# Feed-forward of a one-core transformer layer: Silu and its rounded copy made for pairs of units, VectorE's side work cut into smaller pieces and moved to units of their own

## The chip, the cores and the metric

The kernel runs on one core of one Trainium2 chip. The metric is the device time of one execution in microseconds (us). The kernel before took 795.21 us, the median of 3 runs (792.63 to 796.58).

## What is computed

One post-layernorm layer on x of 2 sequences x 1024 tokens x 128 features: attention with relative positions, then a mixture of 8 experts of which 2 count for a token. The change lies almost wholly in the second half:

```python
    x = _layernorm(x + attn(x))
    # X is that x
    gating = softmax(X @ Wg + bg)                       # 8 experts, the two largest count
    h1 = einsum('bsd,edh->bseh', X, W1) + b1            # 128 -> 256 for every expert
    h3 = einsum('bsd,edh->bseh', X, W3) + b3
    h = silu(h1 * h3)
    expert_outputs = einsum('bseh,eho->bseo', h, W2) + b2   # 256 -> 128
    mixed = sum over the two largest of gating * expert_outputs
    x = _layernorm(x + mixed @ Wf + bf)
```

`_layernorm` has no weights: (x - mean) / sqrt(var + 1e-5).

## The kernel before

The program has three stages: a prologue, the attention (up to about 605 us), and `ffn` (line 1178 on). In the attention the second sequence's last steps are not finished; `ffn` does them beside its own work.

**Units.** `ffn` computes all 8 experts for all tokens. It goes over 64 units (group g of 512 tokens, expert e, half c of the 256 hidden features), 16 units for each of 4 groups. Unit n = 16g + 2e + c. "Pair p" below means units 2p and 2p+1: one expert of one group.

**TensorE.** Each unit has two products of three 512-column matmuls each (`w_hi*x_hi`, `w_lo*x_hi`, `w_hi*x_lo`, lines 1460 to 1462), for W3 and then W1, into five PSUM banks in turn. After unit 2e + 5 of a group stands the down product of expert e (`down_entry`, line 1394): six matmuls, for each half `w2_hi*h_hi`, `w2_lo*h_hi`, `w2_hi*h_lo`. The b2 product (8 small matmuls) comes after unit 14 of each group; expert 4's down product is after unit 13, expert 5's after unit 15. The down products use two PSUM banks in turn: product k waits until VectorE has read product k-2 (`freed`, line 1253). One more bank (SIDE) serves the side work: transposes of the context (`CONTEXT_AT`), the output projection (`PROJECT_AT`), transposes of the normalised tokens (`TOKENS_AT`), the gate logits (`GATES_AT`), the transpose of the gate weights (`GWT_AT`, before unit 30) and the last product with Wf (`FINAL_AT`).

**ScalarE.** For unit n it makes `h3b` = W3 product + b3 (line 1544), then for unit n-1 `hf` = Silu(`hg`) in float32 (line 1525) and, for even units, `h_hi` = the same Silu rounded to float32r (line 1531).

**VectorE.** For unit n it makes `hg` = (W1 product + b1) * `h3b` (line 1649), one unit after each down product `gated` = product * gate weight (`weigh`, line 1625) and adds it to the group's sum (`accumulate`, line 1637); in odd units it rounds `hf` of unit n-2 to `h_hi` (`high`, line 1612). Its side work: the residual sum (1590), mean and variance (`norm_stats`, 1581 and 1584), the inverse roots by Newton steps in two parts of 6 instructions (`inverse_root`, lines 446 to 459; units 8 and 9, 45 and 46, 60 and 61), the ranks of the gates in five parts (`gate_part`, units 23, 25, 26, 27, 28), and the output sums with their statistics (`output_stats`, units 26, 42, 58). Each Newton instruction waits for the one before (`step`).

**GpSimd.** For each unit m in order `h_lo` = `hf` - `h_hi` (`low`, line 1335). Between them: the b2 matrices (`b2diag`, two for each of m = 2 to 5, behind a wait for the loads of b2), the final bias on x (`add_bf`, line 1339, m = 7 and 25), the normalisation (`normalised`, line 1342) of the second sequence's 8 tiles, one for each of m = 10 to 17 behind a wait for the root (`rr`), and the low part of the tokens (m = 18 and 22). What waits in this queue holds all `low` behind it.

**Order.** All engines run in program order and meet by semaphores only; every place named above is a constant of the program.

## Time and profile before

| | us |
|---|---|
| median of 3 runs | 795.21 |
| profiled execution | 793.42, its span 791.60 |
| TensorE busy over the span | 709.4 (90%) |
| VectorE busy | 635.1 (80%) |
| ScalarE busy | 519.1 (66%) |
| GpSimd busy | 501.9 (63%) |
| mean granted TensorE clock | 0.957 of full speed |

TensorE's matmuls overlap in the trace, so its busy time reads high and its idle stretches are what to look for. The idle time before an instruction stands in square brackets in the timeline, with what ended it. A stretch's granted clock is in the column PEclk of the stage table.

### The profile page before, as it was taken

How to read it: one execution, taken by the hardware profiler on the slowest of the kernel's cores; microseconds unless marked ns; L12 is line 12 of the kernel's file. 1: busy time of each engine (PE TensorE's matmuls, PEld its weight loads, DVE VectorE, ACT ScalarE, POOL GpSimd, SP SyncE). 2: the span in 40 equal slices, each digit the busy share in tenths (PEclk: the TensorE clock that was granted, in tenths of full speed). 3: DMA queues.
4: the chain of work that ended last, by engine and by line, in shares of the span. 5: the costliest groups of instructions: out<-in, count | busy, mean ns of one | idle time of the engine just before them, and what ended most of it. 6: DMA issues, size and time to landing. Idle time of an engine off the chain costs nothing. (4 is left out here: it accounts for less than half of the span.)

```text
span 791.6 us, 17273 instructions
## 1 busy us (share of the span) xinstructions
PE 709.4 (90%) x5327; PEld 478.5 (60%) x5390; DVE 635.1 (80%) x1589; ACT 519.1 (66%) x982; POOL 501.9 (63%) x761
## 2 busy tenths in 40 slices
PE   5528699999999999999999999999997889699993
PEld 3226466666666666666666566666544768587772
DVE  4744688888888888898889998878995797867977
ACT  4621377777777777777787678867676557456661
POOL 8555665776577657775676776777052588545583
PEclk9759799999999999999999999999999999889997
DMA  6568878877887788678877778766802600042000
GB/s 189 124 201 245 248 233 244 260 213 227 247 248 207 229 245 252 207 222 243 246 208 211 218 210 248 234 202 204 241 2 72 204 1 1 5 137 74 1 27 27
DMA packets 172089, 139.68 MB, mean 176 GB/s; under 512 B 13360, under 2 KB 158448, under 8 KB 172000
## 3 DMA queue, kind: packets, MB, share of 16 engines
q1 hardware_dynamic: 170336, 135.61, 58.0%
q0 software_dynamic: 1088, 2.83, 1.3%
q8 instruction: 46, 0.75, 0.4%
q14 instruction: 43, 0.35, 0.1%
q10 hardware_dynamic: 576, 0.13, 0.1%
HBM read 97.38 MB, written 40.89 MB: 175 GB/s over the span
## 5 line engine op out<-in xcount | busy, mean ns | idle before, releaser
L1000 ACT ACTIVATE probs<-tps 128x512 f32<-128x512 f32 x512 | 278.5, 597 | 119.8 <-PE tps L873 100.4
L1101 DVE TENSOR_REDUCE st<-nat 128x1 f32<-128x640 f32 (+1 forms) x256 | 218.3, 853 | 0.0
L1097 DVE CUSTOM_DVE_ANT_0 near<-nat,skew 128x384 f32<-128x384 f32 (+1 forms) x256 | 133.2, 520 | 79.8 <-PE nat L838 51.5
L790 POOL TENSOR_SCALAR fix<-cmask,raw 128x128 f32<-128x128 f32 x248 | 89.0, 380 | 154.9 <-ACT raw L1022 154.9
L825 PE MATMUL nat<-kst,qst 126*128 126x192 bf16 (+7 forms) x1056 | 156.1, 271 | 10.7 <-DMA pskew<-skew_ring 5.4
L794 POOL TENSOR_TENSOR raw<-raw,fix 128x1024 f32<-128x1024 f32 x62 | 146.9, 2369 | 5.2
L910 PE MATMUL pv<-probs,vst 128*32 128x512 f32 x1024 | 136.4, 605 | 4.9 <-ACT probs L1000 0.8
L873 PE MATMUL tps<-ident,near 128*128 128x128 f32 x704 | 129.9, 274 | 0.0
L1335 POOL TENSOR_TENSOR h_lo<-hf,h_hi 128x512 fp32r<-128x512 f32 x63 | 84.3, 1350 | 69.0 <-DVE h_hi L1612 56.5
L866 PE MATMUL tps<-qst,kst 128*128 128x512 bf16 (+3 forms) x449 | 123.1, 296 | 3.8 <-ACT probs L1000 1.0
L825 PEld LDWEIGHTS nat<-kst,qst 126*128 126x128 bf16 x1056 | 79.8, 98 | 62.1 <-issue 30.7
L1022 ACT ACTIVATE raw<-misc 128x512 f32<-128x512 f32 x122 | 73.2, 600 | 36.9 <-PE misc L945 31.9
L790 POOL TENSOR_SCALAR fix<-pmask,raw 128x128 f32<-128x128 f32 x248 | 87.6, 376 | 0.2 <-POOL raw L794 0.2
L873 PEld LDWEIGHTS tps<-ident,near 128*128 128x128 f32 x704 | 80.8, 141 | 11.0
L945 PEld LDWEIGHTS misc<-tab,rawqk 128*128 128x128 bf16 x488 | 32.6, 99 | 67.7 <-issue 57.4
L1649 DVE SCALAR_TENSOR_TENSOR hg<-pf,b,h3b 128x512 f32<-128x512 f32 x64 | 47.7, 746 | 31.4 <-ACT h3b L1544 23.7
L1146 DVE TENSOR_SCALAR near<-near,m_hat 128x384 f32<-128x384 f32 (+1 forms) x192 | 71.2, 415 | 0.1
L830 PE MATMUL nat<-ident,pskew 128*128 128x128 f32 x256 | 70.8, 277 | 0.0
L1544 ACT ACTIVATE h3b<-pf,b 128x512 f32<-128x512 f32 x64 | 43.9, 686 | 39.2 <-PE pf L1462 39.0
L945 PE MATMUL misc<-tab,rawqk 128*128 128x128 bf16 x488 | 48.6, 223 | 17.8 <-PEq L79 10.3
L866 PEld LDWEIGHTS tps<-qst,kst 128*128 128x128 bf16 x512 | 49.2, 97 | 21.0 <-ACT probs L1000 16.7
L1525 ACT ACTIVATE hf<-hg 128x512 f32<-128x512 f32 x64 | 40.1, 627 | 25.4 <-DVE hg L1649 18.6
(236 smaller groups left out, 1133.2 us busy)
## 6 DMA issues: line engine op xcount, KB each, us to landing
skew_ring<-raw SPq DMA_DIRECT2D x64, 512.0 KB, 4.0
skew<-skew_ring SPq DMA_DIRECT2D x32, 1024.0 KB, 6.1
pskew<-skew_ring SPq DMA_DIRECT2D x64, 512.0 KB, 6.3
probs<-gates_by_expert SPq DMA_DIRECT2D x4, 1536.0 KB, 9.3
kst<-kparts SPq DMA_DIRECT2D x32, 96.0 KB
skew_ring<-zeros SPq DMA_DIRECT2D x1, 2048.0 KB
kst<-kparts SPq DMA_DIRECT2D x32, 64.0 KB
raw<-in_L_ffn_W SPq DMA_DIRECT2D x2, 1024.0 KB, 11.3
```

Source lines behind the costliest of these rows:

```text
L790: last = nc.gpsimd.tensor_scalar(fix[:, t, :], mask[:], r[:, kind, t, col:col + 1], 0.0, ALU.mult, ALU.add)
L794: nc.gpsimd.tensor_tensor(r[:, kind], r[:, kind], fix[:], ALU.subtract).then_inc(rel_done, 1)
L825: nc.tensor.matmul(o[:, at:at + c1 - c0], q[0:M_ROW, t * P:(t + 1) * P], k[0:M_ROW, side, c0:c1], start=at // QH not in started, stop=Fals ...
L866: last = nc.tensor.matmul(o[:, c0 - h0:c1 - h0], k[0:T_ROWS, side, kt * P:(kt + 1) * P], q[0:T_ROWS, c0:c1], start=first, stop=False, skip ...
L873: last = nc.tensor.matmul(o[:, c - h0:c - h0 + P], G[:, qt, x0:x0 + P], ident[:], start=first, stop=True, is_transpose=True, skip_group_ch ...
L910: last = nc.tensor.matmul(pv[32 * j:32 * j + 32, :], vst[u % 2][:, 2 * g + j // 2, :], probs[:, 4 * g + j, :], start=g == 0, stop=g == 3)
L945: last = nc.tensor.matmul(bank[:, i * P:(i + 1) * P], lhs, tab[:, kind, u % H, :], start=True, stop=True)
L1000: nc.scalar.activation(probs[:, n, :], tps[n % 2][:], ACT.Exp, scale=SCALE).then_inc(exp_done, 1)
L1022: nc.scalar.activation(raw[u % 2][:, kind, 4 * half:4 * half + 4, :].rearrange("p t s -> p (t s)"), bank[:], ACT.Copy).then_inc(raw_copied, 1)
L1097: nc.vector.tensor_tensor_reduce(out=near[u % 2][:, t, x0:x1], in0=nat[t % 2][:, 0:hi - lo], in1=skew[u % 2][:, t, x0:x1], scale=1.0, scal ...
L1101: nc.vector.reduce_max(st[:, t, 1:2], nat[t % 2][:, hi - lo:T], AX_X).then_inc(far_done, 1)
L1335: nc.gpsimd.tensor_tensor(h_lo[:, m % HS, :], hf[m % HF][:], h_hi[:, m % HS, :], ALU.subtract).then_inc(lod, 1)
```

## The change

1. `hg`, `hf`, `h_hi`, `h_lo` become buffers of pairs: `hg` 2 units of 512 columns to 2 pairs of 1024, `hf` 3 units to 2 pairs, `h_hi` and `h_lo` 7 units to 3 pairs. ScalarE makes `h_hi` of a whole pair p (one instruction of 1024 columns) in unit 2p+2 and `hf` of the pair in unit 2p+3. VectorE's rounding (`high`) is gone. The last pair is made in single units.
2. TensorE's down product takes the four matmuls with `h_hi` first and the two with `h_lo` after them.
3. `accumulate` stands one unit later (two units after its down product), never in the same unit as more than one `weigh`.
4. The inverse roots are in four pieces of 3 instructions: in the attention at t = 1, 3, 5, 7 of one slot in place of t = 2 and 4, in `ffn` at units 9 to 12, 44 to 47 and 59 to 62.
5. The statistics stand in units of their own: residual 4 and 6, `stats_of` 5 and 7, `means_of` 6 and 8; outputs 33, 41, 56, their statistics one and their means two units later. The last products with Wf are at units 32, 40 and 55 in place of 25, 41 and 57.
6. Transposes of the context, projection and tokens move one unit forward. The gate parts move to units 24, 26, 27, 28, 29 (the exponential to 25); the transpose of their result stays before unit 30.
7. GpSimd: b2 matrices at m = 3 to 6, normalisation at m = 8 to 15, token low parts at m = 14 and 18, the final bias at 7 and 19, the output's normalisation from m = 46 (before 49).
8. The loads of Wf and bf stand before those of b2. The gates' scratch of the second sequence lies in the context's buffer.

```diff
@@ -442,21 +442,17 @@
-    def improve():
-        step(nc.vector.tensor_tensor(t2, y, y, ALU.mult))
-        step(nc.vector.scalar_tensor_tensor(out=t2, in0=t2, scalar=-0.5, in1=t1, op0=ALU.mult, op1=ALU.mult))
-
     if part == 0:
         step(nc.vector.tensor_scalar(t1, var, EPS, None, ALU.add))
         step(nc.vector.tensor_scalar(t2.bitcast(I32), t1.bitcast(I32), 1, None, ALU.arith_shift_right))
         step(nc.vector.tensor_scalar(y.bitcast(I32), t2.bitcast(I32), -1, 0x5f3759df, ALU.mult, ALU.add))
-        improve()
-        step(nc.vector.scalar_tensor_tensor(out=y, in0=t2, scalar=1.5, in1=y, op0=ALU.add, op1=ALU.mult))
-    if part == 1:
-        improve()
-        step(nc.vector.scalar_tensor_tensor(out=y, in0=t2, scalar=1.5, in1=y, op0=ALU.add, op1=ALU.mult))
-        improve()
-        nc.vector.scalar_tensor_tensor(out=out, in0=t2, scalar=1.5, in1=y, op0=ALU.add, op1=ALU.mult).then_inc(done, 1)
...
+    if part > 0:
+        step(nc.vector.tensor_tensor(t2, y, y, ALU.mult))
+        step(nc.vector.scalar_tensor_tensor(out=t2, in0=t2, scalar=-0.5, in1=t1, op0=ALU.mult, op1=ALU.mult))
+        if part < 3:
+            step(nc.vector.scalar_tensor_tensor(out=y, in0=t2, scalar=1.5, in1=y, op0=ALU.add, op1=ALU.mult))
+        else:
+            nc.vector.scalar_tensor_tensor(out=out, in0=t2, scalar=1.5, in1=y, op0=ALU.add, op1=ALU.mult).then_inc(done, 1)
@@ -1112,10 +1108,10 @@
...
-                    if s == ROOT_AT and t in (2, 4):
+                    if s == ROOT_AT and t % 2 == 1:
...
@@ -1180,7 +1176,7 @@
...
-    HS, HF = 7, 3
+    PAIRS = 3
...
-        hg = [sb(f"hg{i}", [P, QH]) for i in range(2)]
-        hf = [sb(f"hf{i}", [P, QH]) for i in range(HF)]
-        h_hi, h_lo = (sb(n, [P, HS, QH], F32R) for n in ("h_hi", "h_lo"))
+        hg = [sb(f"hg{i}", [P, 2, QH]) for i in range(2)]
+        hf = [sb(f"hf{i}", [P, 2, QH]) for i in range(2)]
+        h_hi, h_lo = (sb(n, [P, PAIRS, 2, QH], F32R) for n in ("h_hi", "h_lo"))
...
-        CONTEXT_AT = {2: 2, 3: 3}
-        PROJECT_AT = {4: 2, 6: 3}
-        ROOT_AT = 8
-        TOKENS_AT = {18: 2, 22: 3}
+        CONTEXT_AT = {1: 2, 2: 3}
+        PROJECT_AT = {3: 2, 5: 3}
+        RESIDUAL_AT = {4: 2, 6: 3}
+        STATS_AT, MEANS_AT = {5: 2, 7: 3}, {6: 2, 8: 3}
+        ROOT_AT = 9
+        TOKENS_AT = {17: 2, 21: 3}
+        NORM_M, LOW_M, BIAS_M = 8, {14: 2, 18: 3}, {7: 0, 19: 1}
         GATES_AT = 23
-        GATE_PARTS = {23: 0, 25: 1, 26: 2, 27: 3, 28: 4}
-        FINAL_AT, OUT_AT = PER_GROUP + 9, PER_GROUP + 10
-        ROOTS2_AT = {2: 45, 3: 60}
+        GATE_PARTS = {24: 0, 26: 1, 27: 2, 28: 3, 29: 4}
+        FINAL_AT = {32: 0, 40: 1, 55: 2}
+        OUT_AT, OUT_STATS_AT, OUT_MEANS_AT = ({n + i: g for n, g in FINAL_AT.items()} for i in (1, 2, 3))
+        ROOTS2_AT = {44: (0, 2), 59: (2, 3)}
+        OUT_M = 46
@@ -1309,11 +1319,11 @@

             gates_out(0)
             weights(0)
+            sp.dma_start(wf[:], a["L0_ffn_Wf"]).then_inc(wf_in, 16)
+            sp.dma_start(bf[:], a["L0_ffn_bf"].partition_broadcast(P)).then_inc(wf_in, 16)
             for e in range(NE):
                 sp.dma_start(b2rep[e * NT:(e + 1) * NT, :], a["L0_ffn_b2"][e].partition_broadcast(NT)).then_inc(b2_in, 16)
             weights(1)
-            sp.dma_start(wf[:], a["L0_ffn_Wf"]).then_inc(wf_in, 16)
-            sp.dma_start(bf[:], a["L0_ffn_bf"].partition_broadcast(P)).then_inc(wf_in, 16)
             gates_out(1)
             weights(2)
@@ ... GpSimd
+            def low(n):
+
+                wait_high(pool, n)
+                if n // 2 < LAST // 2:
+                    pool.wait_ge(hfd, n // 2 + 1)
+                else:
+                    pool.wait_ge(last_f, 1)
+                pair, c = n // 2, n % 2
+                nc.gpsimd.tensor_tensor(h_lo[:, pair % PAIRS, c, :], hf[pair % 2][:, c, :], h_hi[:, pair % PAIRS, c, :],
+                                        ALU.subtract).then_inc(lod, 1)

...
-                if m == 2:
+                if m == 3:
                     pool.wait_ge(b2_in, 16 * NE)
...
-                if m == 7:
+                if m in BIAS_M:
                     pool.wait_ge(wf_in, 32)
-                    add_bf(0)
-                if m == 10:
+                    if BIAS_M[m] == 1:
+                        pool.wait_ge(x1T, GROUPS - HALF_G)
+                    add_bf(BIAS_M[m])
+                if m == NORM_M:
                     pool.wait_ge(rr, 1)
-                if 10 <= m < 10 + NT:
-                    i = NT + m - 10
+                if NORM_M <= m < NORM_M + NT:
+                    i = NT + m - NORM_M
...
-                if m == GATES_AT + 2:
-                    pool.wait_ge(x1T, GROUPS - HALF_G)
-                    add_bf(1)
-                if m == ROOTS2_AT[2] + 4:
+                if m == OUT_M:
                     pool.wait_ge(rr2, 1)
...
@@ ... TensorE
-                    m = PER_GROUP * g + 2 * e
+                    pair = NE * g + e
+                    hi, lo = h_hi[:, pair % PAIRS], h_lo[:, pair % PAIRS]
                     for c in range(2):

-                        wait_high(pe, m + c)
-                        s = (m + c) % HS
-                        nc.tensor.matmul(o[:], w2_hi[:, e, c, :], h_hi[:, s, :], start=c == 0, stop=False)
-                        nc.tensor.matmul(o[:], w2_lo[:, e, c, :], h_hi[:, s, :], start=False, stop=False)
-                        if m + c < LAST:
-                            pe.wait_ge(lod, m + c + 1)
+                        wait_high(pe, 2 * pair + c)
+                        nc.tensor.matmul(o[:], w2_hi[:, e, c, :], hi[:, c, :], start=c == 0, stop=False)
+                        nc.tensor.matmul(o[:], w2_lo[:, e, c, :], hi[:, c, :], start=False, stop=False)
+                    for c in range(2):
+                        if 2 * pair + c < LAST:
+                            pe.wait_ge(lod, 2 * pair + c + 1)
                         else:
                             pe.wait_ge(lo_last, 1)
-                        last = nc.tensor.matmul(o[:], w2_hi[:, e, c, :], h_lo[:, s, :], start=False, stop=c == 1)
+                        last = nc.tensor.matmul(o[:], w2_hi[:, e, c, :], lo[:, c, :], start=False, stop=c == 1)
                 last.then_inc(down, 1)
...
@@ ... ScalarE
+            def silu_high(pair):
+
+                act.wait_ge(hgd, 2 * pair + 2)
+                reused(act, pair)
+                nc.scalar.activation(h_hi[:, pair % PAIRS], hg[pair % 2][:], ACT.Silu).then_inc(hid, 1)
+
+            def silu_full(pair):
+
+                if pair >= 2:
+                    act.wait_ge(lod, 2 * (pair - 1))
+                nc.scalar.activation(hf[pair % 2][:], hg[pair % 2][:], ACT.Silu).then_inc(hfd, 1)
+
...
-                if n >= 1:
-                    silu(n - 1)
-                if n == GATES_AT + 1:
+                if n >= 2 and c == 0:
+                    silu_high(n // 2 - 1)
+                if n >= 2 and c == 1:
+                    silu_full(n // 2 - 1)
+                if n == GATES_AT + 2:
                     act.wait_ge(glog, 1)
                     nc.scalar.activation(gate[:, NT:NTOK, :], logit[:, NT:NTOK, :], ACT.Exp).then_inc(gexp, 1)
-            silu(LAST)
+                if n == LAST:
@@ ... VectorE
-            def high(m):
-
-                v.wait_ge(hfd, m + 1)
-                if m >= HS:
-
-                    g, e, _ = units[m - HS]
-                    v.wait_ge(down, ENTRY[g, e] + 1)
-                nc.vector.tensor_copy(h_hi[:, m % HS, :], hf[m % HF][:]).then_inc(hi_dve, 1)

...
-                if n >= 2:
-                    if n % 2 == 0:
-                        v.wait_ge(hi_act, (n - 2) // 2 + 1)
-                    else:
-                        v.wait_ge(hfd, n - 1)
-                nc.vector.scalar_tensor_tensor(out=hg[n % 2][:], in0=ps[(2 * n + 1) % UP][:], scalar=b1[:, e, c:c + 1],
+                if n >= 4:
+                    v.wait_ge(hid, n // 2 - 1)
+                    v.wait_ge(hfd, n // 2 - 1)
+                nc.vector.scalar_tensor_tensor(out=hg[n // 2 % 2][:, c, :], in0=ps[(2 * n + 1) % UP][:], scalar=b1[:, e, c:c + 1],
                                                in1=h3b[n % 2][:], op0=ALU.add, op1=ALU.mult).then_inc(hgd, 1)
...
-                due = [k] if k < len(entries) and entries[k][2] + 1 == n else []
-                if len(entries) > k + 1 and entries[k + 1][2] + 1 == n:
-                    due.append(k + 1)
-                for j in due:
-                    weigh(j)
-                if n >= 2 and n % 2 == 1:
-                    high(n - 2)
-                for j in due:
-                    accumulate(j)
-                k += len(due)
-                if n in PROJECT_AT:
-                    residual(PROJECT_AT[n])
-                if n - 1 in PROJECT_AT:
-                    v.wait_ge(yadd, PROJECT_AT[n - 1] - HALF_G + 1)
-                    norm_stats(PROJECT_AT[n - 1], rs)
-                if ROOT_AT <= n < ROOT_AT + 2:
+                if k < len(entries) and entries[k][2] + 1 == n:
+                    weigh(k)
+                    k += 1
+                if added_up < len(entries) and entries[added_up][2] + 2 == n:
+                    accumulate(added_up)
+                    added_up += 1
+                if n in RESIDUAL_AT:
+                    residual(RESIDUAL_AT[n])
+                if n in STATS_AT:
+                    v.wait_ge(yadd, STATS_AT[n] - HALF_G + 1)
+                    stats_of(STATS_AT[n])
+                if n in MEANS_AT:
+                    means_of(MEANS_AT[n], 4 * (MEANS_AT[n] - HALF_G + 1), rs)
+                if ROOT_AT <= n < ROOT_AT + 4:

                     v.wait_ge(rs, 2)
                     inverse_root(nc, step, nw, mv[:, NT:NTOK, 1], rstd[:, NT:NTOK], rr, n - ROOT_AT)
-                if n == GATES_AT:
...
+                if n in OUT_AT:
+                    output(OUT_AT[n], SIDE)
+                if n in OUT_STATS_AT:
+                    v.wait_ge(fy, OUT_STATS_AT[n] + 1)
+                    stats_of(OUT_STATS_AT[n])
+                if n in OUT_MEANS_AT:
+                    means_of(OUT_MEANS_AT[n], NT + 4 * (OUT_MEANS_AT[n] + 1), rs2)
+                for at, (g0, g1) in ROOTS2_AT.items():
+                    if at <= n < at + 4:
+                        tiles = slice(4 * g0, 4 * g1)
+                        v.wait_ge(rs2, g1)
                         inverse_root(nc, step, nw, mv[:, tiles, 1], rstd[:, tiles], rr2, n - at)
-            high(LAST)
...
+            for j in range(added_up, len(entries) - 1):
+                if j >= k:
+                    weigh(j)
+                accumulate(j)
+            pair = LAST // 2
+            v.wait_ge(last_hi, 2)
+            v.wait_ge(last_f, 2)
+            nc.vector.tensor_tensor(h_lo[:, pair % PAIRS, 1, :], hf[pair % 2][:, 1, :], h_hi[:, pair % PAIRS, 1, :], ALU.subtract)\
                 .then_inc(lo_last, 1)
-            for j in range(k, len(entries)):
-                weigh(j)
-                accumulate(j)
-            output_stats(GROUPS - 1, 1)
+            weigh(len(entries) - 1)
+            accumulate(len(entries) - 1)
+            output(GROUPS - 1, 1)
+            v.wait_ge(fy, GROUPS)
+            stats_of(GROUPS - 1)
+            means_of(GROUPS - 1, NT + 4 * GROUPS, rs2)
             v.wait_ge(rt2, 1)
             i = NTOK - 4
             step(nc.vector.reciprocal(rstd[:, i:NTOK], rstd[:, i:NTOK]))
```

## Rows read from the trace of the kernel before

**Rows 1.** Stage table: busy us (instructions) of each engine, PEclk, DMA share, GB/s
```profile
605.50:643.40 37.90, 33.18 (x139) 26.02 (x140) 29.77 (x60) 21.73 (x38) 18.57 (x20) 0.91 0.49 144
643.40:680.50 37.10, 37.10 (x180) 30.20 (x178) 29.54 (x49) 26.55 (x45) 29.64 (x25) 1.00 0.00 1
680.50:698.00 17.50, 11.37 (x34) 7.97 (x33) 12.22 (x24) 5.56 (x10) 8.64 (x6) 0.71 0.34 106
```

**Rows 2.** TensorE's waits, 605 to 785: engine, line, waited for: total us, times, longest
```profile
PE pf L1414 <- DVE gated L1625: 6.4, 3, 3.7
PE pf L1449 <- DVE gwx L487: 4.3, 1, 4.3
PE pf L1420 <- POOL h_lo L1335: 3.0, 2, 2.0
PE pf L1460 <- DVE hg L1649: 2.6, 1, 2.6
PE pf L1428 <- DVE raw L1637: 2.1, 1, 2.1
```

**Rows 3.** Groups by line, 585 to 780: names, shapes xcount | busy, mean ns | idle before
```profile
L1335 POOL TENSOR_TENSOR h_lo<-hf,h_hi 128x512 fp32r<-128x512 f32 x63 | 84.3, 1350 | 69.0 <-DVE h_hi L1612 56.5 <-ACT h_hi L1531 12.4
L1649 DVE SCALAR_TENSOR_TENSOR hg<-pf,b,h3b 128x512 f32<-128x512 f32 x64 | 47.7, 746 | 31.4 <-ACT h3b L1544 23.7 <-PE pf L1462 7.2
L1544 ACT ACTIVATE h3b<-pf,b 128x512 f32<-128x512 f32 x64 | 43.9, 686 | 39.2 <-PE pf L1462 39.0
L1525 ACT ACTIVATE hf<-hg 128x512 f32<-128x512 f32 x64 | 40.1, 627 | 25.4 <-DVE hg L1649 18.6 <-POOL h_lo L1335 6.6
...
L1637 DVE TENSOR_TENSOR raw<-gated,raw 128x512 f32<-128x512 f32 x25 | 20.7, 827 | 2.3
...
L1625 DVE TENSOR_TENSOR gated<-pf,probs 128x512 f32<-128x512 f32 x26 | 17.7, 681 | 0.0
L1612 DVE CAST h_hi<-hf 128x512 fp32r<-128x512 f32 x32 | 17.7, 553 | 0.0
...
L1342 POOL TENSOR_SCALAR xb<-raw,mv,rstd 128x128 f32<-128x128 f32 x8 | 7.5, 934 | 0.0
```

**Rows 4.** Groups of ScalarE by shape, whole span: its one form of 1024 columns
```profile
L345 ACT ACTIVATE probs<-rest 128x1024 bf16<-128x1024 f32 x5 | 5.3, 1053 | 5.1 <-DVE rest L393 5.1
```

**Rows 5.** Timeline of TensorE: starts of two down products, and one b2 product
```profile
738.88 0.39 PE L1414 MATMUL pf<-h_hi,w_hi 128*128 128x512 f32 x1
...
743.08 0.39 PE L1414 MATMUL pf<-h_hi,w_hi 128*128 128x512 f32 x1
...
768.00 1.16 PE L1404 MATMUL pf<-gwT,b2diag 64*128 64x128 f32 x8
```

**Rows 6.** Timeline of TensorE: two matmuls in a row behind its wait at 636
```profile
640.15 0.63 PE L1462 MATMUL pf<-x_lo,tab 128*128 128x512 f32 x1
640.58 0.63 PE L1460 MATMUL pf<-x_hi,rawqk 128*128 128x512 f32 x1
```

**Rows 7.** Timeline of GpSimd: its wait for b2's loads, and the final bias
```profile
622.44 0.86 POOL L1352 TENSOR_SCALAR b2diag<-b2rep,tile_mask 64x128 f32<-64x128 f32 x2 [4.03 <-DMA b2rep<-in_L_ffn_b]
...
634.56 2.38 POOL L1339 TENSOR_TENSOR xb<-xb,bf 128x1024 f32<-128x1024 f32 x1
```

**Rows 8.** Timeline of VectorE: two root instructions beside that bias
```profile
634.66 2.30 DVE L446 TENSOR_TENSOR nw<-nw 128x8 f32<-128x8 f32 x1
636.99 1.18 DVE L447 SCALAR_TENSOR_TENSOR nw<-nw 128x8 f32<-128x8 f32 x1
```

**Rows 9.** Timeline of VectorE in the gates: `hg` of unit 26, and the result
```profile
675.79 0.75 DVE L1649 SCALAR_TENSOR_TENSOR hg<-pf,b,h3b 128x512 f32<-128x512 f32 x1 [0.49 <-PE pf L1462]
...
688.40 0.27 DVE L487 TENSOR_TENSOR gwx<-gate,rank 128x64 f32<-128x64 f32 x1
```

**Rows 10.** Timeline of TensorE: the last matmul of unit 63
```profile
770.36 0.40 PE L1462 MATMUL pf<-x_lo,rawqk 128*128 128x512 f32 x1
```

**Rows 11.** Timeline of VectorE: the last addition to a group's sum
```profile
783.23 0.69 DVE L1637 TENSOR_TENSOR raw<-gated,raw 128x512 f32<-128x512 f32 x1
```

More of the change, by code:

```diff
@@ L1207, in ffn @@
         gates = dict((n, keep[n]) for n in ("logit", "gate", "gmax", "rank", "gwx", "later"))
-        gates["beats"] = sb("beats", [P, NT, NE, NE])
-        gates["ties"] = sb("ties", [P, NT, NE, NE])
+        pairs = keep["ctx"][:, 0:NT, :].rearrange("p t d -> p (t d)").rearrange("p (a t e f) -> p a t e f", a=2, t=NT, e=NE)
+        gates["beats"], gates["ties"] = pairs[:, 0], pairs[:, 1]
         gate, gwx = keep["gate"], keep["gwx"]
@@ L1577, in step, with stats_of, means_of @@
                 v.wait_ge(dv, count[0])
-            def norm_stats(g, done):
+            def stats_of(g):
                 for i in range(4 * g, 4 * g + 4):
-                    last = nc.vector.bn_stats(stats[:, i, :], y[:, i, :])
-                step(last)
+                    nc.vector.bn_stats(stats[:, i, :], y[:, i, :]).then_inc(st_done, 1)
+            def means_of(g, count, done):
+                v.wait_ge(st_done, count)
                 for i in range(4 * g, 4 * g + 4):
@@ L1592, in residual, with output @@
                                         ALU.add).then_inc(yadd, 1)
-            def output_stats(g, bank):
+            def output(g, bank):
                 v.wait_ge(fin, g + 1)
@@ L1688, in _ @@
                         v.wait_ge(gexp, 1)
-                    gate_part(nc, step, gates, 1, GATE_PARTS[n], glog if n == GATES_AT else gwd)
-                if n > OUT_AT - 1 and n % PER_GROUP == OUT_AT % PER_GROUP:
-                    output_stats(n // PER_GROUP - 1, SIDE)
-                for g2, at in ROOTS2_AT.items():
-                    if at <= n < at + 2:
-                        tiles = slice(0, NT) if g2 == HALF_G else slice(4 * g2 - 4, 4 * g2)
-                        v.wait_ge(rs2, g2)
-                        inverse_root(nc, step, nw, mv[:, tiles, 1], rstd[:, tiles], rr2, n - at)
@@ L1697, in _ @@
-            high(LAST)
-            v.wait_ge(hi_dve, len(units) // 2)
-            nc.vector.tensor_tensor(h_lo[:, LAST % HS, :], hf[LAST % HF][:], h_hi[:, LAST % HS, :], ALU.subtract)\
-                .then_inc(lo_last, 1)
-            for j in range(k, len(entries)):
-                weigh(j)
-                accumulate(j)
-            output_stats(GROUPS - 1, 1)
+                    gate_part(nc, step, gates, 1, GATE_PARTS[n], glog if GATE_PARTS[n] == 0 else gwd)
+                if n in OUT_AT:
+                    output(OUT_AT[n], SIDE)
```

67 lines of the change are left out of this document (34 added, 33 removed).

## The prediction, written before the changed kernel was run

> **What bounds the kernel now.** I read the stage table first. From 643.4 to 680.5 TensorE is busy all the time at full clock [rows 1]: there the feed-forward can't get faster by anything this change does, since it removes no matmul. Two down products in that steady state start 743.08 - 738.88 = 4.20 us apart [rows 5]; this is the period of a pair of units, 18 matmuls of 0.233 us. In the stretches 605.5 to 643.4 and 680.5 to 698 TensorE is not full and its granted clock is 0.91 and 0.71 [rows 1]. So the price of all side work is the list of TensorE's waits [rows 2]: 6.4 us for a down bank that VectorE has not read (1.9 at 732, 3.7 at 770, 0.8 in the tail), 4.3 for the gates, 3.0 for `h_lo`, 2.6 for `hg`, 2.1 for the last sum. The wait for `hg` is followed by matmuls that start 0.43 us apart in place of 0.233 [rows 6]: a long wait is paid a second time, by the lower clock (1.2 in place of 2.4 GHz) of the matmuls behind it.
>
> **A pair's cycle after the change**, from TensorE's start of unit 2q: up products 0 to 1.40 and 1.40 to 2.80, down product of pair q-2 from 2.80 to 4.20. ScalarE: a 512-column instruction takes 0.63 to 0.69 us [rows 3], one of 1024 columns 1.05 [rows 4]. Two `h3b` and two of 1024 are 1.37 + 2.11 = 3.5 us of 4.20; before, 1.37 + 3 x 0.63 = 3.3. It has room. `hf` of pair q-2 is ready at about 0; GpSimd's two `h_lo` of 1.3 us [rows 3] end at 2.6, and TensorE wants the second at 2.80 + 5 x 0.233 = 3.96: **margin 1.3 us**. VectorE loses 32 roundings of 0.55 us, 17.7 in all [rows 3]; two `hg`, one product, one sum are 1.49 + 0.68 + 0.83 = 3.0 of 4.20. In the steady state nobody reaches TensorE, so these parts are worth 0 by themselves, and their worth is in the places below. Reordering the matmuls of the down product costs nothing and gives `h_lo` 0.5 us more, which is in the margin.
>
> **The places, one by one** (minus is time saved, against the profiled execution).
>
> *Start-up, +0.8.* The second projection moves to unit 5 and needs SIDE, which VectorE frees by `residual` in its unit 4, behind the splits of W2. By my count that is at 616.9, and TensorE is there at 615.6: 1.3 us of wait, of which the early places of the transposes give back about 0.5. Bounds 0 and 1.3.
>
> *The wait for b2's loads, -3.6.* GpSimd sat 4.03 us until 622.44 [rows 7] in front of `low(3)`, and TensorE 2.0 us behind it [rows 2]; 8 slow matmuls then cost 8 x 0.2 = 1.6. The wait now stands behind `low(3)`, and the next `h_lo` wanted is that of pair 2, in unit 9, at about 627.0: 622.44 + 0.86 + 1.3 = 624.6. The loads of Wf and bf are now ahead of b2's in SP's queue, 128 KB more and some 1.4 us of issue; `low(5)` (two more b2 matrices and 1.3 us later, 626.6) then has 0.6 us of room, so between 0 and 0.8 us of wait comes back. I take 0.
>
> *First root and normalisation, +3.4: the place that decides.* Before, in the root's second half, one instruction of 0.17 us took 2.30 us, as long as the bias addition on GpSimd beside it, the next took 1.18 [rows 7, 8]; `hg` came late, 2.6 us of wait and 8 x 0.2 = 1.6 of slow clock, 4.2 in all. This is gone in that form: a piece of 3 instructions stands between two `hg`. But `rr` now comes with unit 12 in place of 9, while GpSimd asks for it behind `low(8)` in place of `low(10)`. Behind this wait stands `low(9)`, the second half of pair 4, whose down product is at unit 13. GpSimd does `low(8)` at the start of unit 12's cycle. With no instruction held, VectorE finishes unit 12 (`hg`, product, last piece) at 1.6 + 0.75 + 0.7 + 0.55 = 3.6 in that cycle; the first tile takes 0.93 [rows 3] and `low(9)` 1.3, so `h_lo` is there at 5.9 to 6.2, and TensorE wanted it at 3.96: wait 2.2. With the second piece (unit 10) falling on the bias addition (m = 7, by my count 631.0 to 633.4) its instructions are held as in rows 8, by 2.1 and 1.0: wait 2.2 + 3.1 = 5.3. I take 5.3, as the same two jobs meet as before, with 2.3 of slow clock: 7.6 - 4.2 = +3.4. Lower bound 2.2 + 1.6 - 4.2 = -0.4; upper, with the first piece held too and a longer slow stretch, +6.
>
> *Units 16 to 19, +2.1.* The sum of b2's product moves from unit 15 to 16, and down product 6 (after unit 17) wants its bank. In the cycle of unit 16 VectorE has `hg` until 2.3, a product until 3.0, this sum until 3.7; TensorE is there at 2.8 (+0.35 by the transposes): 0.6. And at m = 14 one `low` pair now carries two tiles and the token low part: 2 x 1.3 + 2 x 0.93 + 1.4 = 5.9 us in a cycle of 4.20, margin 1.3, with GpSimd already behind by the eight tiles (2 x (1.3 + 0.93) = 4.5 a cycle): about 1.5. Bounds 0 and 2.5.
>
> *Gates, -0.9.* From unit 26's `hg` to the result took 688.67 - 675.79 = 12.9 us [rows 9], and TensorE waited 4.3 for it before unit 30. VectorE now has on this way, by its own instructions: unit 26: 0.7 + 0.7 + 0.9; unit 27: 0.7 + 0.7 + 1.4; unit 28: 0.7 + 0.7 + 1.9; unit 29: 0.7 + 0.8 + 1.4: 11.3 us. The output sum with its statistics (2.0) and the roundings left it, a further `hg` and sum came in. -1.6. The last product of group 0 (0.8 us of TensorE) no longer lies in front of that wait: +0.8, so -0.8; with 0.1 of smaller waits, -0.9. Bounds -2 and +2 (the exponential with its table loads now stands between 1024-column instructions).
>
> *Second root, -0.6.* Before 1.9 + 0.4. Pieces of about 1.3 us (0.55 and the holds) in units 44 to 47 bring VectorE to 0.7 + 0.7 + 1.3 = 2.7 us a unit, 5.4 a pair, 1.2 over the cycle, twice (less 1.1 for the b2 product [rows 5]); up to 3 us behind costs nothing by itself, but down product 6 of group 2 wants the b2 sum of unit 48, 0.9 late without any lag. I take 1.7; bounds 0.9 and 2.8.
>
> *Tail, -3.0.* Before, unit 63's up product ended at 770.7 and the last sum at 783.92 [rows 10, 11], 13.2 us, of which 3.7 are the wait at 770. After: `hg(63)` at 0.9, two sums by 2.3, down product 6 to 4.1 (its `h_lo` are ready at 3.7), the product and sum of 5, product of 6 at 5.1, its sum 6.0, the last `h_lo` on VectorE 7.5 with one hold, down product 7 at 8.0, sum at 9.5. That is 3.7 less. VectorE enters with a lag of 1 to 2 us, since pieces stand in units 59 to 62: 0.7 comes back. Bounds -5 and -1.
>
> *Attention, 0.* The same 12 root instructions at other t; GpSimd needs the result in the next slot. Bounds -1 and +1.
>
> **Sum:** 0.8 - 3.6 + 3.4 + 2.1 - 0.9 - 0.6 - 3.0 = -1.8. The span becomes 789.8, the profiled execution's own time 793.4 - 1.8 = 791.6. The median before is 1.8 above that execution, so I give 795.2 - 1.8 = 793.4, rounded down to 793.2.
>
> **A rule beside the rows.** A root instruction of 8 columns, with two inputs in SBUF, lasted as long as GpSimd's instruction beside it [rows 7, 8], while `hg`, with one input in PSUM, keeps its 0.75 us on average over the stage [rows 3]. The Trainium skill (SBUF — State Buffer, section "SBUF: two separate sides") says that the port pair which both engines share is locked for a whole instruction, and that VectorE takes part in this when it has two SBUF inputs or runs in a two-port mode. The trace agrees: 2.30 us beside an instruction of 2.38. It speaks against cutting roots into pieces for its own sake, as each of the 12 instructions takes the lock alone wherever it stands. If each of the first piece's met a new GpSimd instruction too, the sum by the rule would be 2 us higher, +0.2.
>
> **Rivals.**
> - *The root is not held* (chance 0.28). The bias addition falls between two pieces, the wait for `low(9)` is 2.2, GpSimd is less behind at m = 14. -1.8 - 3.8 - 1.0 = -6.6: 788.6, down to 785 if the tail gives its 5. For it: a piece is 0.55 us long and VectorE has 1.2 us free in each cycle. Against it: rows 7 and 8 show the same meeting, and the pieces sit in four units in a row.
> - *The `h_lo` of every pair comes late* (chance 0.16, the one on the slower side). ScalarE, then GpSimd, now start a pair's remainder only when both halves are through; the margin is 1.3 us. If the chain is more than 1.3 us longer than I count (a port hold of 1 us on `low`, `hf` pushed behind a late `h3b`), TensorE waits in each of some 29 pairs. 0.3 us over the margin costs 29 x 0.3 = 8.7: 802. For it: under the tiles the cycle of GpSimd is 4.5 against 4.20. Against it: `low` has no rounding beside it now, and no hold on it is in the steady rows.
> - *The change gives nothing*: each wait removed comes back at its new place, with the slow clock behind it (chance 0.16): 795.
>
> **How the numbers follow.** Forecast, 0.40: 793.2, own range 790 to 797. The range of all: 785 takes in the short root with most of its tail, 800 most of the late remainders; about 2 in 10 stay outside. 0.5%, about what can be told from no change, is 4 us: faster (below 791.2) is the first rival and a tenth of the forecast's own spread with better tails, 0.28 + 0.08 = 0.36; slower (above 799.2) 0.16, with 0.02 from the first root at its upper end: 0.18; the rest 0.46.
>
> **What would show it.** The steady pair still 4.20 us. GpSimd's wait for b2 with no TensorE wait behind it. One new wait of 2 to 6 us of a matmul with `h_lo` at unit 13, with GpSimd idle for VectorE's last root instruction, and a granted clock below 1 behind it. A wait under 1 us in unit 17's place and at 49. The gates' wait still 4 to 6 us. No wait for a down bank at 770, and 9 to 10.5 us from unit 63 to the last sum. If TensorE waits for `h_lo` in the steady cycles, the second rival holds. The forecast is wrong if the wait at unit 13 is missing.

## The result and the profile after

The changed kernel takes 797.75 us (median of 20 runs, 793.22 to 799.23), the kernel before, beside it on the same chip, 791.95 (789.55 to 796.6, 20 runs): **ratio 1.0059, 95% interval 1.0041 to 1.0076**, 0.6% slower, 4.7 us (the medians differ by 5.8). The forecast was 793.2, a gain of 2 against the 795.2 of the kernel before at that time. The time lies inside the range of all (785 to 800), 0.75 above the forecast's own (790 to 797), and by the ratio on the slower side, to which it gave 0.18. The profiled execution took 797.62, its span 795.5 against 791.6. The attention ended 1.75 us earlier in this execution (unit 0 at 603.78 in place of 605.53), so the feed-forward stage is 5.65 us longer, close to what the timed runs say. The attention itself may have gained: unit 0 started at 605.5 and 606.1 in the two profiled kernels whose attention has its root in two parts (before, and the pairs alone below), at 600.3 to 605.0 in the ten with four pieces. With one or two executions of each kernel this isn't shown; the forecast took a gain of 0 there, at most 1.

The head of the page (busy time, share, instructions):

```profile
PE 714.6 (90%) x5390; PEld 477.9 (60%) x5390; DVE 626.3 (79%) x1557; ACT 526.3 (66%) x952; POOL 504.0 (63%) x761
```

The stage table, with the same three stretches as [rows 1], here from unit 0 at 603.8:

```profile
603.80:641.80 38.00, 30.36 (x140) 24.02 (x141) 29.27 (x56) 22.78 (x31) 20.77 (x21) 0.97 0.44 144
641.80:682.00 40.20, 38.99 (x166) 30.96 (x165) 22.30 (x33) 27.03 (x35) 28.63 (x24) 0.90 0.00 1
682.00:701.00 19.00, 11.85 (x37) 8.66 (x36) 12.18 (x17) 6.79 (x10) 6.43 (x5) 0.64 0.25 85
```

The second stretch, at full clock and without an idle TensorE before, now has 0.90: the slow clock behind the first root's wait falls into it. TensorE's waits of the feed-forward, to hold against [rows 2]:

```profile
PE pf L1435 <- POOL h_lo L1349: 6.4, 3, 4.5
PE pf L1464 <- DVE gwx L483: 6.2, 1, 6.2
PE pf L1428 <- DVE raw L1655: 4.1, 3, 2.4
PE pf L1428 <- DVE gated L1643: 2.5, 2, 1.8
PE pf L1475 <- DVE hg L1665: 2.4, 1, 2.4
PE pf L1443 <- DVE raw L1655: 1.6, 1, 1.6
```

The waits for a down bank went from 6.4 to 4.1 + 2.5, the gates' from 4.3 to 6.2, `h_lo` from 3.0 to 6.4, and `hg` is at 2.4 (2.6 before). The groups that answer to [rows 3, 4]:

```profile
L1349 POOL TENSOR_TENSOR h_lo<-hf,h_hi 128x512 fp32r<-128x512 f32 x63 | 87.4, 1402 | 67.4 <-ACT hf L1543 67.4
...
L1543 ACT ACTIVATE hf<-hg 128x1024 f32<-128x1024 f32 x31 | 32.7, 1055 | 0.0
L1537 ACT ACTIVATE h_hi<-hg 128x1024 fp32r<-128x1024 f32 x31 | 32.6, 1052 | 3.1 <-DVE hg L1665 3.1
...
L1655 DVE TENSOR_TENSOR raw<-gated,raw 128x512 f32<-128x512 f32 x28 | 27.3, 977 | 0.3
```

The roundings left VectorE as planned, and ScalarE's 1024 columns take the 1.05 us that were counted. Two things are new. GpSimd waits for ScalarE alone; before, it waited for VectorE in most cases (56.5 us `<-DVE h_hi`). And VectorE's sum went from 827 to 977 ns.

**Where the 5.65 us are.** By the start of TensorE's first matmul of a unit, place by place, with the forecast beside it:

| stretch | before | after | difference | forecast |
|---|---|---|---|---|
| unit 0 to 12: start-up, wait for b2 | 29.46 | 26.18 | -3.3 | -2.8 |
| 12 to 16: first root, normalisation | 13.94 | 20.93 | +7.0 | +3.4 |
| 16 to 20 | 8.82 | 10.59 | +1.8 | +2.1 |
| 24 to 33: gates | 31.00 | 31.93 | +0.9 | -0.9 |
| 33 to 50: second root | 40.88 | 41.30 | +0.4 | -0.6 |
| 60 to the end: tail | 29.42 | 28.27 | -1.15 | -3.0 |

A plus is time lost. The stretches between (20 to 24, 50 to 60) agree to 0.05 us; the steady pair still takes 4.20.

The place that decides, in the timelines. VectorE, the first piece of the root:

```profile
626.00 1.27 DVE L446 TENSOR_SCALAR nw<-mv 128x8 f32<-128x8 f32 x1
627.30 5.53 DVE L447 TENSOR_SCALAR nw<-nw 128x8 int32<-128x8 int32 x1
632.86 0.17 DVE L448 TENSOR_SCALAR nw<-nw 128x8 int32<-128x8 int32 x1
...
638.48 0.17 DVE L455 SCALAR_TENSOR_TENSOR rstd<-nw 128x8 f32<-128x8 f32 x1
```

GpSimd beside it:

```profile
627.22 0.72 POOL L1367 TENSOR_SCALAR b2diag<-b2rep,tile_mask 64x128 f32<-64x128 f32 x2
627.91 1.29 POOL L1349 TENSOR_TENSOR h_lo<-hf,h_hi 128x512 fp32r<-128x512 f32 x1
629.17 2.40 POOL L1354 TENSOR_TENSOR xb<-xb,bf 128x1024 f32<-128x1024 f32 x1
631.54 1.25 POOL L1349 TENSOR_TENSOR h_lo<-hf,h_hi 128x512 fp32r<-128x512 f32 x1
638.76 0.79 POOL L1357 TENSOR_SCALAR xb<-raw,mv,rstd 128x128 f32<-128x128 f32 x1 [5.96 <-DVE rstd L455]
```

TensorE:

```profile
633.88 0.50 PE L1475 MATMUL pf<-x_hi,tab 128*128 128x512 f32 x1 [2.36 <-DVE hg L1665]
...
641.19 0.80 PE L1435 MATMUL pf<-h_lo,w_hi 128*128 128x512 f32 x1 [4.50 <-POOL h_lo L1349]
```

An instruction whose own time is 0.17 us lasts 5.53, to the very end of GpSimd's stretch without a gap (632.8), over five of its instructions (two b2 matrices, `low`, the bias, `low`). "Held" below means this: the time beyond an instruction's own, spent beside GpSimd's work. Everything of VectorE is late behind it: `hg`, for which TensorE waits 2.36, and the root, for which GpSimd waits 5.96 in front of the first tile, with `low(9)` behind that tile and TensorE's 4.50 behind `low(9)`. The units that follow run at the lower clock until about 649.6. Without waits units 12 to 16 take 1.4 + 2.8 + 5.5 = 9.7 us (the first two steps from the combined kernel below, the last from before's 5.49), so the place holds 11.2 us in excess now: 2.4 + 4.5 of waits and 4.3 for the slow clock. Before it held 4.2.

### The profile page after: what moved, and what is told of

Read it like the earlier page. It is cut to its first block and busy times, and to the rows that moved or that the text cites. A ratio compares the mean times of both kernels' runs of the same rounds, so it can differ in the third digit from the quotient of the medians.

```text
span 795.5 us, 17270 instructions
## 1 busy us (share of the span) xinstructions
PE 714.6 (90%) x5390; PEld 477.9 (60%) x5390; DVE 626.3 (79%) x1557; ACT 526.3 (66%) x952; POOL 504.0 (63%) x761
## 5 line engine op out<-in xcount | busy, mean ns | idle before, releaser
L862 PE MATMUL tps<-qst,kst 128*128 128x512 bf16 (+3 forms) x512 | 141.8, 306 | 1.8 <-ACT probs L996 1.0
L1349 POOL TENSOR_TENSOR h_lo<-hf,h_hi 128x512 fp32r<-128x512 f32 x63 | 87.4, 1402 | 67.4 <-ACT hf L1543 67.4
L834 PE MATMUL nat<-swap,pskew 128*128 128x128 f32 x192 | 52.1, 272 | 0.0
```

What stands on the lines that cost most here:

```text
L862: last = nc.tensor.matmul(o[:, c0 - h0:c1 - h0], k[0:T_ROWS, side, kt * P:(kt + 1) * P], q[0:T_ROWS, c0:c1], start=first, stop=False, skip ...
L1349: nc.gpsimd.tensor_tensor(h_lo[:, pair % PAIRS, c, :], hf[pair % 2][:, c, :], h_hi[:, pair % PAIRS, c, :], ALU.subtract).then_inc(lod, 1)
```

## The experiments

**The theory** after this result: the holds that GpSimd's unbroken work puts on VectorE, and the position of the normalisation in GpSimd's queue, cost the first root's place its 7 us; gates and tail are further places of the same kind. **The rivals:** the pairs themselves (ScalarE, `hf`) are the loss; or the two waits at unit 13 are one lag, and mending either cause gives all. The first four kernels ran beside a before of 791.65 (31 runs), the next four beside 792.48 (29), the last two beside 794.05 (19); so ratios are to be compared, and the changed kernel's is 1.0059. The last two (the gate weights' second run, and the last experiment) ran on another chip than the eight before them. "Feed-forward" is from unit 0 to the end of the span in the profiled execution: 186.1 before, 191.7 changed.

**The normalisation asked for two units later, as before:**

```diff
-        TOKENS_AT = {17: 2, 21: 3}
-        NORM_M, LOW_M, BIAS_M = 8, {14: 2, 18: 3}, {7: 0, 19: 1}
+        TOKENS_AT = {18: 2, 22: 3}
+        NORM_M, LOW_M, BIAS_M = 10, {15: 2, 19: 3}, {7: 0, 20: 1}
```

> The changed kernel with GpSimd's normalisation started at m = 10 as before (it was 8), so that low(9) no longer stands behind the wait for the first root; the token transposes go back to units 18 and 22, their low parts to m = 15 and 19, the bias to m = 20. Theory (the wait for rr in front of low(9) is the larger part of the loss): the 4.5 us wait for h_lo at unit 13 and most of the slow clock behind it go, the 2.4 us wait for hg stays: 6 to 8 us faster than the changed kernel. Rival (the hold of VectorE's root instruction by GpSimd is the whole loss, the wait only shows it): the wait for hg stays and grows, at most 2 us gained.

Measured 791.54, ratio 0.9991 (0.9962 to 1.0020), 0.7% or 5.4 us less than the changed kernel; feed-forward 184.4, 7.3 less. Of the 7.3, 5.8 lie in units 12 to 16 (15.1 in place of 20.9). Another 2.2 lie in units 24 to 33, where the edit does nothing: the wait for the gates is 6.2 in both, but it is followed by 3.9 us at half clock here and by 8.7 in the changed kernel. So 5.8 is the edit's size, and the timed runs agree. The wait for `h_lo` at unit 13 is gone, although VectorE was held even longer:

```profile
625.90 6.74 DVE L447 TENSOR_SCALAR nw<-nw 128x8 int32<-128x8 int32 x1
```

TensorE waited 3.6 for `hg` and only that. So the queue position adds a second wait to the late root's first, and taking it back wins back the loss against before, within the interval.

**The first root in two parts, the last piece two units earlier:**

```diff
-                if ROOT_AT <= n < ROOT_AT + 4:
+                if ROOT_AT <= n < ROOT_AT + 2:
...
-                    inverse_root(nc, step, nw, mv[:, NT:NTOK, 1], rstd[:, NT:NTOK], rr, n - ROOT_AT)
+                    for piece in range(2):
+                        inverse_root(nc, step, nw, mv[:, NT:NTOK, 1], rstd[:, NT:NTOK], rr, 2 * (n - ROOT_AT) + piece)
```

> The changed kernel with the first root of the feed-forward in two parts of 6 instructions at units 9 and 10 in place of four pieces at 9 to 12. Theory (the root comes too late for low(9)): rr comes about two units of VectorE earlier (3 us), the 4.5 us wait for h_lo shrinks to 1 to 2: 3 to 5 us faster. Rival (small pieces are what keeps hg in time): the hg wait of 2.4 us grows by as much, no gain.

Measured 791.28, ratio 0.9991 (0.9975 to 1.0006), feed-forward 184.6. It mends the same place from the other end: no wait for `h_lo` at unit 13, 2.9 for `hg`, and the shift held 5.49 still (start-up lost 1.2 us more at SIDE in this execution, 2.03 in place of 0.8; as in the kernel above, 2.4 less in units 24 to 33 is the clock behind the same wait). Spreading the root over four units without moving the one who asks for it costs what the queue position costs.

**The final bias of the first tokens taken out of this stretch:**

```diff
-        NORM_M, LOW_M, BIAS_M = 8, {14: 2, 18: 3}, {7: 0, 19: 1}
+        NORM_M, LOW_M, BIAS_M = 8, {14: 2, 18: 3}, {22: 0, 19: 1}
```

> The changed kernel with the 2.4 us bias addition of GpSimd moved from m = 7 to m = 22, away from the first root. In the changed kernel one root instruction of 0.17 us took 5.5 us, as long as four GpSimd instructions in a row with this addition among them. Theory (that hold makes hg late by 2.4 us and rr late by as much again): the hold falls to 1.3 us or less, the wait for hg goes, the wait for h_lo shrinks to about 2: 4 to 8 us faster. Rival (only the order of rr and low(9) counts): the wait for h_lo stays at 4, under 2 us gained.

Measured 793.98, ratio 1.0023 (1.0002 to 1.0044), feed-forward 188.7, 3.0 less. With a gap in GpSimd's work the hold ends early and `hg` is in time, while `h_lo` is still late by 3.9, where about 2 was expected:

```profile
626.37 1.26 DVE L446 TENSOR_SCALAR nw<-mv 128x8 f32<-128x8 f32 x1
627.66 1.93 DVE L447 TENSOR_SCALAR nw<-nw 128x8 int32<-128x8 int32 x1
```

The hold is therefore worth 3 us here (units 12 to 16 take 17.8 in place of 20.9) and the place of the normalisation 5.8.

**The transpose of the gate weights two units later, twice** (the second run because the profiled execution and the others of the first differed):

```diff
-        GWT_AT = {0: 0, 30: 1}
+        GWT_AT = {0: 0, 32: 1}
```

> The changed kernel with the transpose of the second sequence's gate weights before unit 32 in place of 30. Theory (the 6.2 us wait before unit 30 is only there because the transpose stands before VectorE can have finished the ranks): that wait and the slow clock behind it (about 4 us) go, 7 to 10 us faster. Rival (the loads of the gate weights, which start behind it, then come too late for group 2): a new wait of VectorE's gated product near unit 38 takes it back, under 3 us gained.

> The kernel of e4 once more, since its profiled execution (786.2) and its other ones (median 793.9) differ. If e4's profile showed what all executions do, with an attention that happened to start the feed-forward early (600.3), then this profile has unit 0 at 603 to 605, a feed-forward of 183 to 185 us behind it and 789 to 791, and the median would have to be 790. If the feed-forward itself comes out in two ways, with the gate wait moved or not, this profile shows a feed-forward of 187 to 190 us and 793 to 794, with waits that e4's profile did not have between units 29 and 50.

First: 793.94, ratio 1.0028 (1.0009 to 1.0046), but the profiled execution 786.24, the lowest by 6 us. Second: 794.36, ratio 1.0008 (0.9987 to 1.0029), profiled 794.77. The gates' wait of 6.2 is gone, and 3.27 us of a wait for a down bank come at unit 31: by the two ratios some 0.3 to 0.5% gained against the changed kernel, less than the 7 to 10 us expected; the new wait came at unit 31 and not near 38. The two profiled executions have the same waits, to 0.05 us, up to unit 31; still units 14 to 16 took 7.27 us in the first and 9.27 in the second. In the stage table (column PEclk) the 4.48 wait ends at 637.8 in the first and 641.4 in the second:

```profile
638.00:642.00 4.00, 4.00 (x11) 2.87 (x12) 0.75 (x2) 1.63 (x2) 4.00 (x5) 0.50 0.00 0
642.00:646.00 4.00, 4.00 (x20) 3.31 (x19) 1.95 (x3) 1.64 (x2) 1.01 (x2) 0.95 0.02 4
```

```profile
642.00:646.00 4.00, 4.00 (x13) 2.97 (x12) 1.14 (x2) 1.63 (x2) 4.00 (x5) 0.50 0.00 0
646.00:650.00 4.00, 4.00 (x12) 3.10 (x12) 0.50 (x2) 1.62 (x2) 0.17 (x1) 0.50 0.02 4
```

The same wait is followed by 4.6 us at half clock in the one and 9.0 in the other. The two ran on different chips, but that isn't the reason: the kernel with the later roots in two parts (below) does the same up to unit 29, ran on the first one's chip, and took 9.05 us in units 14 to 16 behind a wait of 4.49. That makes 2.0 of the 4.8 us by which the two feed-forwards (183.9 and 188.7) differ; another 1.6 follow between units 30 and 33 and 1.2 behind unit 60, and the attention ended 3.6 earlier in the first. So one profiled execution of this kernel can't size an edit to better than some 4 us; the expectation that the feed-forward itself comes out in two ways was right, but not by other waits.

**The kernel before with the pairs alone** (parts 1 and 2 of the change, and the gates' scratch in the context's buffer, from part 8; the sums, roots and all other side work at before's places, so no short diff):

> The kernel before with the pairs alone: ScalarE's Silu and rounded copy for pairs, no rounding on VectorE, the h_hi matmuls of a down product first; roots, statistics, gate parts, normalisation, final products and loads stand where they stood before, in the attention too. Theory (pairs are worth nothing by themselves and the loss is the schedule's): the feed-forward within 2 us of the kernel before, and about 5 us faster than the changed kernel; the waits for b2's loads and for the first root's hg are there as before. Rival (later h_lo costs in many pairs): several waits of TensorE for h_lo, 4 us or more slower than the kernel before.

Measured 790.78, ratio 0.9961 (0.9938 to 0.9984), feed-forward 184.7 (1.4 less than before). The pairs alone gain, so they are not the cause of the loss. Place by place, 2.1 are gained up to unit 16, 1.2 lost in units 20 to 24 and 2.0 in 24 to 33, and 2.7 gained behind unit 60. The wait for b2's loads, expected to stay, is 0.18 at TensorE (2.0 before); TensorE reached unit 7 1.3 us later here, of which 1.1 went in unit 0, so what took it away isn't shown. But the pairs bring holds at both places with them, the first root and the gates. At the old places of the side work VectorE shows:

```profile
629.37 5.14 DVE L448 TENSOR_SCALAR nw<-nw 128x8 int32<-128x8 int32 x1
...
678.28 1.75 DVE L473 TENSOR_TENSOR ctx<-gate 128x512 f32<-128x512 f32 x1
679.95 1.77 DVE L474 TENSOR_TENSOR ctx<-gate 128x512 f32<-128x512 f32 x1
```

and GpSimd beside the latter two (of the gates' ranks):

```profile
677.76 5.12 POOL L1350 TENSOR_TENSOR h_lo<-hf,h_hi 128x512 fp32r<-128x512 f32 x3
```

Before, the same two instructions took 0.69 us each (677.85 to 679.14), with GpSimd idle from 676.57, since its next `low` waited for VectorE's own rounding:

```profile
682.30 1.58 POOL L1335 TENSOR_TENSOR h_lo<-hf,h_hi 128x512 fp32r<-128x512 f32 x1 [5.73 <-DVE h_hi L1612]
```

The wait for the gates is 6.3 in this kernel and was 4.3 before, with the gate parts in the same units.

**The b2 matrices four at m = 3 and 4:**

```diff
-                if 3 <= m < 7:
-                    for i in (2 * m - 6, 2 * m - 5):
+                if 3 <= m < 5:
+                    for i in range(4 * m - 12, 4 * m - 8):
```

> The changed kernel with the b2 matrices made four at a time at m = 3 and 4 in place of two at m = 3 to 6. In all kernels so far that have the late root, its second instruction (the integer shift) began just behind the first b2 matrix of m = 6 and was held over that matrix and all GpSimd instructions in a row behind it (5.5 us; 1.9 us where the bias was elsewhere). Theory (short GpSimd instructions in a row do not let VectorE in): without b2 matrices there, each root instruction is held for one GpSimd instruction at most, 1.3 or 2.4 us; the wait for hg at unit 13 (2.4 us) falls by 1 us or more. Rival (any row of GpSimd instructions without a gap holds it): the shift is held by low, bias and low again, 4 us or more.

Measured 795.64, ratio 1.0037 (1.0009 to 1.0065); feed-forward 185.8 in the profiled execution (791.2, among the low ones of this kernel; 4.1 less in units 12 to 16, and 2.5 less in units 24 to 33 behind the same wait). The timed 0.2% is the better size. The hold splits up and `hg` is in time, but 4.5 of `h_lo` stay. That wait is as long with holds of 1.1, 1.0 and 2.2 us in the first piece as with 1.1 and 5.4; the 2.2 us by which the latter are longer had gone into the wait for `hg`:

```profile
625.56 1.27 DVE L446 TENSOR_SCALAR nw<-mv 128x8 f32<-128x8 f32 x1
626.86 1.21 DVE L447 TENSOR_SCALAR nw<-nw 128x8 int32<-128x8 int32 x1
628.11 2.33 DVE L448 TENSOR_SCALAR nw<-nw 128x8 int32<-128x8 int32 x1
```

GpSimd has no gap here either (625.3 to 631.6, the bias in it), and VectorE still got in after each of its instructions. The reading tried here, that VectorE loses its turn where GpSimd's short b2 instructions follow each other, fell with the last run below.

**Second and third root in two parts** (the same edit as for the first root, at 44, 45 and 59, 60):

> The changed kernel with the second and third root in two parts of 6 instructions (units 44, 45 and 59, 60) in place of four pieces (44 to 47, 59 to 62). Theory (four pieces bring VectorE into the last units late; each piece is held once or twice by low): the wait of 1.8 us for the down bank at the end of unit 63 goes and the end comes 1 to 2.5 us earlier, counted from unit 60. Rival (holds fall on whatever stands there): the wait moves to unit 61 and the end stays within 0.5 us.

Measured 797.37, ratio 1.0044 (1.0025 to 1.0064), not told apart from the changed kernel. From unit 60 to the end it is 27.0 us in place of 28.3: the second wait for a down bank shrinks from 2.42 to 0.31, and three waits for `h_lo` of 0.24 to 0.65 take part of that back. The wait of 1.8 in front of it, which was expected to go, stayed at 1.77.

**All of these together** (normalisation at m = 10, bias at m = 22, b2 matrices early, gate weights at 32, later roots in two parts):

> The changed kernel with everything that should help: normalisation from m = 10, first bias at m = 22, b2 matrices at m = 3 and 4, gate transpose before unit 32, and the second roots in two parts at 44, 45 and 59, 60. Theory (the waits are separate and add): no wait at unit 13 over 1 us, none for the gates before unit 32; the feed-forward 8 to 13 us shorter than the changed kernel's, 3 to 7 us shorter than before. Rival (a removed wait comes back at the next place): within 2 us of the best single change, 7 us under the changed kernel.

Measured **784.15** (781.76 to 785.47), ratio **0.9880** (0.9853 to 0.9907): 1.2% faster than the kernel before and the best of all. The feed-forward is 175.9, 10.1 less than before and 15.8 less than the changed kernel's, where 8 to 13 were expected: units 12 to 16 give 9.4, 24 to 33 5.1, the end 1.4. Its waits:

```profile
PE pf L1428 <- DVE gated L1643: 7.6, 4, 3.1
PE pf L1443 <- DVE raw L1655: 1.6, 1, 1.6
...
PE pf L1435 <- POOL h_lo L1349: 1.4, 2, 0.9
```

No wait for `hg`, none for the gates, none for `h_lo` at unit 13; units 12 to 16 take 11.5 us (20.9 changed), and the granted clock is 1.00 from 600 to 640. What comes back is the wait for a down bank, 3.1 of it at unit 31. The first root's instructions are held for one GpSimd instruction each:

```profile
625.90 1.26 DVE L446 TENSOR_SCALAR nw<-mv 128x8 f32<-128x8 f32 x1
627.20 1.22 DVE L447 TENSOR_SCALAR nw<-nw 128x8 int32<-128x8 int32 x1
```

**Normalisation later and b2 matrices early, the bias left where it was:**

> The first place alone, with both of its parts mended: the normalisation is asked for at m = 10 in place of 8 (as in e1), and the b2 matrices stand four each at m = 3 and 4 (as in e6). Theory (two separate waits, each with its own cause: the hg wait at unit 13 from the held shift, the h_lo wait there from the place of the normalisation in GpSimd's queue): both waits are gone, no root instruction is held over more than one GpSimd instruction, unit 16 starts about 38 to 39 us after unit 0 (changed kernel 47.1, e1 41.3, e6 43.2), and the feed-forward is 8 to 9 us shorter than that of the changed kernel: 789 to 790. Rival (the two waits are one lag seen at two places, and mending one of them gave nearly all): unit 16 at 41 us, 791.5 as in e1.

Measured 790.71, ratio 0.9959 (0.9938 to 0.9981), feed-forward 184.4, unit 16 at 41.4: the numbers of the rival, for another reason than it gave. The `h_lo` wait is gone and 3.06 for `hg` are back, as now the sum in front of the root is held over six GpSimd instructions. VectorE:

```profile
626.42 8.39 DVE L1655 TENSOR_TENSOR raw<-gated,raw 128x512 f32<-128x512 f32 x1
634.73 0.16 DVE L446 TENSOR_SCALAR nw<-mv 128x8 f32<-128x8 f32 x1
```

GpSimd, on end from 625.65 to 634.26:

```profile
625.65 3.78 POOL L1349 TENSOR_TENSOR h_lo<-hf,h_hi 128x512 fp32r<-128x512 f32 x3
629.39 2.39 POOL L1354 TENSOR_TENSOR xb<-xb,bf 128x1024 f32<-128x1024 f32 x1
631.75 2.51 POOL L1349 TENSOR_TENSOR h_lo<-hf,h_hi 128x512 fp32r<-128x512 f32 x2
```

No short instruction lies beside it. Like every hold of 5 us and more in these runs it ends where GpSimd's unbroken stretch ends, give or take the instruction's own time, and the bias is in that stretch. The bias alone doesn't make such a hold: with the b2 matrices early it stood in an unbroken stretch too. With the bias moved, in the combined kernel, GpSimd has a gap from 628.4 to 630.0, and the longest hold is 1.3.

## Why the forecast failed

**The step that failed** is the first root's sum, "5.3, with 2.3 of slow clock: 7.6 - 4.2 = +3.4", and in it the words "this is gone in that form" for the 4.2 us of before. The wait for `low(9)` came at unit 13 with GpSimd idle for the last root instruction, 4.5 against 5.3. But the held root did not only push the normalisation; it pushed `hg` as well, by 2.36. The forecast held two instructions of the second piece (unit 10) by 2.1 and 1.0, the length of the one GpSimd instruction beside each, as [rows 7, 8] seemed to show. In the run the bias began at 629.2 and not at 631.0, and it was the first piece (unit 9) that was held: by 1.1 beside one `low`, and then by 5.4. And the slow clock cost 4.3 in place of 2.3. Together 11.2 in place of 7.6: 3.6 of the 7.45 us between the forecast for the feed-forward (-1.8) and the result (+5.65); gates and tail add 1.8 each, the second root 1.0, and the other places give 0.8 back. The rival "the root is not held" was wrong for the same reason.

**Gates, -0.9, came out +0.9.** From unit 26's `hg` (678.34) to the result it took 13.9 us, against 11.3 counted and 12.9 before [rows 9]. The timeline of VectorE:

```profile
682.61 1.79 DVE L473 TENSOR_TENSOR ctx<-gate 128x512 f32<-128x512 f32 x1
684.33 1.76 DVE L474 TENSOR_TENSOR ctx<-gate 128x512 f32<-128x512 f32 x1
...
687.38 1.59 DVE L477 TENSOR_TENSOR ctx<-ctx,later 128x512 f32<-128x512 f32 x1
...
691.95 0.27 DVE L483 TENSOR_TENSOR gwx<-gate,rank 128x64 f32<-128x64 f32 x1
```

Three of 0.69 each, held for 3.1 us in all beside four `low` in a row:

```profile
682.34 6.08 POOL L1349 TENSOR_TENSOR h_lo<-hf,h_hi 128x512 fp32r<-128x512 f32 x4 [3.05 <-ACT hf L1543]
```

Without them it is 9.8 us of VectorE's own time and 1.0 of waiting for `h3b` in unit 27, so the count of 11.3 had left room for 1.5. The forecast counted that VectorE loses its roundings and missed what they did besides: they had paced GpSimd, so that it stood idle beside the ranks. The pairs-only kernel shows that this comes with the pairs.

**Tail, -3.0, came out -1.15.** From the end of unit 63's up product (775.67) to that of the last sum (787.86) it takes 12.2 us, against 9 to 10.5 forecast and 13.2 before, and two waits for a down bank stand there, 1.8 and 2.4, where none was to be. VectorE:

```profile
777.73 1.30 DVE L455 SCALAR_TENSOR_TENSOR rstd<-nw 128x4 f32<-128x4 f32 x1
778.96 0.74 DVE L1665 SCALAR_TENSOR_TENSOR hg<-pf,b,h3b 128x512 f32<-128x512 f32 x1
779.62 1.17 DVE L1655 TENSOR_TENSOR raw<-gated,raw 128x512 f32<-128x512 f32 x1
```

`hg(63)` ends 4.0 us after the product, where 0.9 had been counted: five root instructions from unit 59 on are held by 1.0 to 1.15 each. The lag was seen and priced at 0.7; it is about 3. The kernel with the later roots in two parts gives 1.3 back.

**Second root, -0.6, came out +0.4:** the lag of VectorE over units 44 to 47 again, with the wait for the b2 sum at unit 49 (1.46, 0.9 without a lag by the count).

**What held:** the steady pair at 4.20; ScalarE's 1.05; start-up and b2's loads, -3.3 against -2.8 (b2's wait is 2.27 on GpSimd, nobody waits for it); units 16 to 19, +1.8 against +2.1; no late `h_lo` in the steady cycles, so the rival on the slower side was not what made the kernel slower. That was the forecast's own first root, +7.0 where its upper bound was +6, with gates and tail beside it.

**Left open:** which handovers of GpSimd's work VectorE gets. Beside four `low` in the gates, and with the b2 matrices early, it got those that it waited for; in the last run above it missed five in a row. And the timed ratios resolve what a single edit returns only for the first root (0.7%) and the pairs alone; the 0.1 to 0.5% of the others lie near or within their intervals.
